# A two-layer graph kernel on one core: x's second load in two parts, three early pieces behind the first of the last four panels, XB read in place

## The chip, the cores and the metric

The kernel runs on one core of a Trainium2 chip. The metric is device time in microseconds (us). An engine is named as in the profile: PE is TensorE (PEld its weight loads), DVE is VectorE, ACT is ScalarE, POOL is GpSimd, and SP (SPq) is SyncE, whose queue issues all data transfers of this kernel.

## What is computed

x is 5120 x 64, adj is 5120 x 5120, all in float32. Cut to what matters:

```python
# layer 0
u = par_u[0]*par_u[1] * (diag_u[:, None]*x[:2048] @ W_u) + x[:2048]
i = par_i[0]*par_i[1] * (diag_i[:, None]*x[2048:] @ W_i) + x[2048:]
e = concatenate([u, i])
h = adj @ (adj.T @ e)
x = layernorm(x + layernorm(h)*gamma + beta + x)
# layer 1
XB = x @ B.T
hidden = tanh(concatenate([x, t]) @ W1 + b1)
comm = adj @ XB - sum(adj, axis=1)[:, None] * XB
x = layernorm(x + hidden @ W2 + b2 + comm)
```

So adj is multiplied three times: by its transpose (`adj.T @ e`, called Y here), by itself with Y, and once more with XB. The row sums of adj come out of the second product through a column of ones.

## The kernel before

**Layout.** adj is cut along its columns into 20 panels (`PANELS`), and a panel into 5 pieces (`CHUNKS`), each 128 partitions x 2048 floats (1 MB). `ring` in SBUF holds 4 panels (`SLOTS`), 20 pieces. A second copy of adj in row order (`adj_rows`) supplies part of the first product as "loaded" pairs of 512 KB, four to a panel (`LOADS`). The other part is "made" on the chip, three units to a panel (`MADES`): DVE turns 32x32 blocks of a piece (`turn_blocks`, L594), and DVE, ACT and POOL copy the blocks to their places (L602, L470, L404).

**Pass 1.** For each of the 20 panels PE runs the first product (L712), turns and sums Y (L753), and runs the second product of the panel before (L744) into the five PSUM banks `acc`. There are 60 made units; unit n is done when `dve_placed`, `act_placed` and `pool_placed` have reached n + 1.

**Between the passes.** The result of layer 0 is finished in six batches (`BATCHES`; the first is one tile of chunk 4, the second the rest of it, then chunks 0 to 3). For each batch, DVE takes two normalisations with the step `z + x_rows` between them (L662), where `x_rows` is 2x + beta, which POOL forms beforehand in `xrow` from a second load of x (L411, L414), in the order 4, 0, 1, 2, 3 (`CHUNK_ORDER`). PE turns the batch (`turn_x1`), ACT copies it, PE multiplies it by B (`x1_times_b`) and ACT copies the result to `xb` (L530). The first batch's work stands amid the last second products: after part 7 of 10 comes `turn_x1(0)`, after part 8 `x1_times_b(0)`.

**Pass 2.** The third product (`third_product`, L804: adj by XB, 8 matmuls for a piece) also goes by panels. The first four panels are those still in the ring; the other 16 are loaded again. SP issues the load of a piece as soon as the third product of the piece that holds its place is counted in `third_done` (`load_again`, L363 to L366). Pieces 0 and 1 of the last panel (`EARLY = 2`) are not in that stream: they are loaded into `scratch` between the passes (L357 to L361). The stream is thus 16 x 5 - 2 = 78 loads.

**Weights of the third product.** For the first panels they are read from `xb`. From the round k = 1 on POOL copies each 128 columns to `xb_stage` (L423), four panels ahead, and PE waits for `xb_staged`. Once all 12 are copied, POOL multiplies xb by the row sums in place and subtracts it from `xrow` (L431, L436); the result is the base that is added to acc at the end.

**The end.** In the last two panels (slots 2 and 3 of the last round) PE goes by pieces: slot 2's piece c, for c under `EARLY` slot 3's early piece c, and `turn_u` for the chunk before; then slot 3's other pieces. ACT copies acc with the bias (L546), `turn_u` transposes into a PSUM bank, DVE adds the base (L670) and takes the moments (L622, L626), ACT the square root (L510), DVE the reciprocal (L629), POOL subtracts and scales (L442, L447) for chunks 0 to 3, DVE for chunk 4 (L635, L640), SP stores (L381). The lines of the end that set an order:

```python
for c in range(CHUNKS):
    pe.wait_ge(landed[SLOTS - 2][c], k * 16 + 16 * (CHUNKS + 1))
    third_product(SLOTS - 2, before_last, c)
    if c < EARLY:
        pe.wait_ge(early_landed[c], 16)
        third_product(SLOTS - 1, last_panel, c, early=True)
    if 0 < c <= EARLY:
        turn_u(c - 1)
```

**Scratch.** `scratch` is 12288 floats a partition: 4 buffers of loaded pairs (0 to 4095), 2 units of turned blocks (4096 to 8191), 2 made units (8192 to 12287). Behind pass 1 `xb` is at 0, `work` and `th` at 2560, `xb_stage` at 3584, `xrow` at 4096 to 6655 (so it lies in both units of turned blocks), the small tiles of the normalisations behind it, and the two early pieces in the two made units.

Of the kernel before, what the change touches and what calls it, by code (L numbers as in the profile page):

```python
# [33 lines left out]
D = 64  # L34
N = 5120
HALVES = 2
CHUNKS = 5
# [16 lines left out]
BUFFERS = 4  # L54
# [5 lines left out]
CHUNK_ORDER = [CHUNKS - 1] + list(range(CHUNKS - 1))  # L60


BATCHES = [(CHUNKS - 1, 0, 1), (CHUNKS - 1, 1, TILES)] + [(c, 0, TILES) for c in range(CHUNKS - 1)]
NORMS = 2 * len(BATCHES)

# [22 lines left out]
BLOCKS_BEFORE_Y = 3  # L88


EARLY = 2


def gnn_kernel(nc, adj, adj_rows, x, matrices, columns, lines, out):
    with ExitStack() as ctx:
# [36 lines left out]

        def early_piece(c, f, h):

            at = early_at + c * PIECE
            tiles = scratch[:, at:at + PIECE].rearrange("p (t g j) -> p t g j", t=TILES, j=P)
            return tiles[:, :, h * HALVES + f, :]

# [20 lines left out]
        xb = scratch[:, 0:CHUNKS * BANK]  # L159
        work = scratch[:, CHUNKS * BANK:(CHUNKS + 1) * BANK]  # L160
        th = scratch[:, (CHUNKS + 1) * BANK:(CHUNKS + 2) * BANK]
        xb_stage = scratch[:, (CHUNKS + 2) * BANK:(CHUNKS + 2) * BANK + SLOTS * HALVES * D]
        xrow_at = BUFFERS * PAIR
        xrow = scratch[:, xrow_at:xrow_at + CHUNKS * BANK]
        norm_at = xrow_at + CHUNKS * BANK
        early_at = BUFFERS * PAIR + MADE_BUFFERS * UNIT

        def norm_part(n, first, width):

            at = norm_at + (n % 2) * ROWS8 * 10 + first * ROWS8  # L170
            return scratch[:, at:at + width * ROWS8]

        def stats(n):
            return norm_part(n, 0, 6)
# [32 lines left out]

        def blocks_of(v):

            at = BUFFERS * PAIR + (v % MADE_BUFFERS) * UNIT  # L210
            return scratch[:, at:at + UNIT]

        def made_unit(v):
# [29 lines left out]

        x_loaded = sem("x_loaded")
        x_again = sem("x_again")
        small_loaded = sem("small_loaded")
        landed = [[sem(f"landed_{s}_{c}") for c in range(CHUNKS)] for s in range(SLOTS)]
        early_landed = [sem(f"early_landed_{c}") for c in range(EARLY)]
# [32 lines left out]
        x1t_copied = sem("x1t_copied")  # L281
        xb_ready = sem("xb_ready")
        xb_copied = sem("xb_copied")
        xb_staged = sem("xb_staged")
        third_done = sem("third_done")
        hidden_ready = sem("hidden_ready")
        tanh_ready = sem("tanh_ready")
# [13 lines left out]
        def _(sp):  # L301
# [47 lines left out]
                round_of_loads(k)  # L349
            round_of_loads(ROUNDS - 1, last=True)  # L350

            sp.wait_ge(dve_placed, PANELS * MADES)
            sp.wait_ge(act_placed, PANELS * MADES)
            sp.wait_ge(pool_placed, PANELS * MADES)
            sp.dma_start(xrow, x).then_inc(x_again, 16)
            sp.wait_ge(made_used, PANELS * MADES)
            for c in range(EARLY):  # L357
                at = early_at + c * PIECE
                first_row = ((PANELS - SLOTS - 1) * CHUNKS + c) * P
                sp.dma_start(scratch[:, at:at + PIECE], adj[first_row:first_row + P, :]  # L360
                             ).then_inc(early_landed[c], 16)  # L361
# [23 lines left out]
        def _(pool):  # L385
# [21 lines left out]

            pool.wait_ge(pool_placed, PANELS * MADES)
            pool.wait_ge(x_again, 16)
            for n, c in enumerate(CHUNK_ORDER):  # L410
                nc.gpsimd.tensor_tensor(chunk(xrow, c), chunk(xrow, c), chunk(xrow, c),  # L411
                                        ALU.add).then_inc(x2_step, 1)
                pool.wait_ge(x2_step, 2 * n + 1)
                nc.gpsimd.tensor_tensor(rows(chunk(xrow, c)), rows(chunk(xrow, c)),  # L414
                                        beta_sb[:, :].unsqueeze(1).to_broadcast([P, ROWS8, D]),
                                        ALU.add).then_inc(x2_step, 1)

            with pool.Fori(1, CHUNKS - 1) as k:
                for slot in range(SLOTS):

                    pool.wait_ge(third_done, k * (SLOTS * CHUNKS) + (slot + 1) * CHUNKS)
                    pool.wait_ge(xb_copied, k + 3)
                    nc.gpsimd.tensor_copy(  # L423
                        xb_stage[:, slot * HALVES * D:(slot + 1) * HALVES * D],
                        xb[:, bass.ds(k * BANK + slot * HALVES * D, HALVES * D)]).then_inc(xb_staged, 1)

            pool.wait_ge(rowsum_ready, len(BATCHES))
            pool.wait_ge(x1_turned, len(BATCHES))
            pool.wait_ge(xb_staged, SLOTS * (CHUNKS - 2))
            for c in range(CHUNKS):  # L430
                nc.gpsimd.tensor_tensor(  # L431
                    rows(chunk(xb, c)), rows(chunk(xb, c)),
                    rowsum[:, c * ROWS8:(c + 1) * ROWS8].unsqueeze(2).to_broadcast([P, ROWS8, D]),
                    ALU.mult).then_inc(scaled_xb, 1)
                pool.wait_ge(scaled_xb, c + 1)
                nc.gpsimd.tensor_tensor(chunk(xrow, c), chunk(xrow, c), chunk(xb, c),  # L436
                                        ALU.subtract).then_inc(base_ready, 1)

            for c in range(CHUNKS - 1):
                n = NORMS + c  # L440
# [11 lines left out]
        def _(act):  # L452
# [88 lines left out]
            nc.scalar.activation(table_warm[:, 1:2], eps_sb[:, 0:1], ACT.Sqrt)  # L541

            for c in range(CHUNKS):
                done = 2 * (c + 1) if c < EARLY else CHUNKS + c + 1
                act.wait_ge(third_done, (PANELS - 2) * CHUNKS + done)
                nc.scalar.activation(chunk(e_ht, c), acc[:, c, :], ACT.Identity,  # L546
                                     bias=b2_sb[:, 0:1]).then_inc(ut_copied, 1)
                if c > 0:
                    square_root(NORMS + c - 1, ROWS8)
# [3 lines left out]
        def _(dve):  # L553
# [92 lines left out]
            for b, (c, t0, t1) in enumerate(BATCHES):  # L646
                tiles = (t1 - t0) * HALVES
                h_rows, z, x_rows = (a[:, t0 * P:t1 * P] for a in (bank_a, work, chunk(xrow, c)))
                dve.wait_ge(h_turned, max(b, 1))
                nc.vector.tensor_copy(rowsum[:, c * ROWS8 + t0 * HALVES:c * ROWS8 + t1 * HALVES],  # L650
                                      last_feature(h_rows)).then_inc(rowsum_ready, 1)
                dve.wait_ge(rowsum_ready, b + 1)
                nc.vector.memset(last_feature(h_rows), 0.0).then_inc(rowsum_cleared, 1)
                dve.wait_ge(rowsum_cleared, b + 1)
                inverse_deviations(h_rows, 2 * b, tiles)
                normalise(z, h_rows, 2 * b, tiles)

                nc.vector.tensor_tensor(rows(z), rows(z), gamma_sb[:, :].unsqueeze(1).to_broadcast([P, tiles, D]),
                                        ALU.mult).then_inc(gamma_step, 1)
                dve.wait_ge(gamma_step, 2 * b + 1)  # L660
                dve.wait_ge(x2_step, 2 * (CHUNK_ORDER.index(c) + 1))
                nc.vector.tensor_tensor(z, z, x_rows, ALU.add).then_inc(gamma_step, 1)  # L662
                dve.wait_ge(gamma_step, 2 * b + 2)
                inverse_deviations(z, 2 * b + 1, tiles)
                normalise(x_rows, z, 2 * b + 1, tiles)

            for c in range(CHUNKS):
                dve.wait_ge(u_turned, c + 1)
                dve.wait_ge(base_ready, c + 1)
                nc.vector.tensor_tensor(chunk(xrow, c), (bank_a, bank_v, bank_y)[c % 3][:, :], chunk(xrow, c),  # L670
                                        ALU.add).then_inc(z_ready, 1)
                dve.wait_ge(z_ready, c + 1)
                if c >= 2:
                    dve.wait_ge(z_normed, c - 1)
                inverse_deviations(chunk(xrow, c), NORMS + c, ROWS8)
# [3 lines left out]
        def _(pe):  # L679
# [193 lines left out]
                    pe.wait_ge(z_ready, c - 2)  # L873
                turn_chunk((bank_a, bank_v, bank_y)[c % 3], e_ht, c, u_turned)

            def staged(k, u):
                pe.wait_ge(xb_staged, k * SLOTS + (u + 1 - SLOTS))
                return xb_stage[:, u * HALVES * D:(u + 1) * HALVES * D]


            with pe.Fori(1, CHUNKS - 2) as k:
                for u in range(SLOTS):
                    third_of_panel(k, u, staged(k, u))

            k = CHUNKS - 2
            for u in range(SLOTS - 2):
                third_of_panel(k, u, staged(k, u))

            before_last, last_panel = staged(k, SLOTS - 2), staged(k, SLOTS - 1)
            for c in range(CHUNKS):  # L890
                pe.wait_ge(landed[SLOTS - 2][c], k * 16 + 16 * (CHUNKS + 1))
                third_product(SLOTS - 2, before_last, c)
                if c < EARLY:
                    pe.wait_ge(early_landed[c], 16)
                    third_product(SLOTS - 1, last_panel, c, early=True)
                if 0 < c <= EARLY:
                    turn_u(c - 1)
            for c in range(EARLY, CHUNKS):
                pe.wait_ge(landed[SLOTS - 1][c], k * 16 + 16 * (CHUNKS + 1))
                third_product(SLOTS - 1, last_panel, c)  # L900
                if c > EARLY:
                    turn_u(c - 1)
            turn_u(CHUNKS - 1)
# [44 lines left out]
```

## Time and profile before

| | |
|---|---|
| median of 3 runs | 614.57 us (614.3 to 614.67) |
| the profiled execution's own time | 611.49 us |
| its span in the trace | 609.7 us |
| mean granted TensorE clock | 0.982 |
| PE busy | 574.0 us (94%) |
| DVE / ACT / POOL busy | 360.7 / 265.0 / 277.7 us |
| moved by DMA | 235.36 MB, mean 386 GB/s |
| last load of pass 1's rows issued | about 361 us |
| stream of pass 2: first issue | 399.06 us |

The span runs from the first to the last instruction of the trace; the profiled execution's own time is 1.8 us longer. Times inside the trace are us from the span's start. Matmuls are pipelined and their ends are modelled, so two neighbouring PE rows may overlap by a tenth or two. In a timeline a row has its start, its length, the engine, the line, the operation, what it writes and reads, how often, and in brackets the idle time of the engine before it with what ended it.

### The profile page before, as it was taken

The numbers are of one execution on the slowest core, as the hardware profiler recorded it, in microseconds if no ns is written. First come the engines' busy times: TensorE is split into PE (matmuls) and PEld (weight loads), VectorE is DVE, ScalarE is ACT, GpSimd is POOL, SyncE is SP. The second block draws the span as 40 slices with busy tenths as digits, with TensorE's granted clock in tenths as the row PEclk, the third lists the DMA queues.
The fourth block names the chain that finished last, engine by engine and source line by source line (L and its number), as shares of the span: only waits on it lengthen the run. The fifth ranks groups of instructions, "written<-read, shape, count | busy, mean of one in ns | idle before, by whom it ended". The sixth has DMA issues, their size and how long they took to land.

```text
span 609.7 us, 10001 instructions
## 1 busy us (share of the span) xinstructions
PE 574.0 (94%) x3480; PEld 262.0 (43%) x3480; DVE 360.7 (59%) x628; ACT 265.0 (43%) x459; POOL 277.7 (46%) x408
## 2 busy tenths in 40 slices
PE   5479999999999999999999999899999999999793
PEld 5244554555454555454555545333433333333231
DVE  2999787879878788988787882457640000000036
ACT  2576675656676666667665664211121300000011
POOL 0576676667676666667666765600000000003323
PEclk9589999999999999999999999999999999999998
DMA  7999999999999999999999962379999999999992
GB/s 305 422 418 417 416 417 418 417 418 415 417 418 416 420 419 417 419 419 417 420 417 420 417 256 87 138 302 423 422 421 420 420 422 421 422 421 422 421 420 102
DMA packets 38907, 235.36 MB, mean 386 GB/s; under 512 B 4320, under 2 KB 4704, under 8 KB 15584
## 3 DMA queue, kind: packets, MB, share of 16 engines
q1 hardware_dynamic: 38880, 235.02, 93.9%
q8 instruction: 14, 0.23, 0.2%
q14 instruction: 13, 0.11, 0.0%
HBM read 233.69 MB, written 1.31 MB: 385 GB/s over the span
## 4 chain that ended last, share of the span: by engine, by line
PE 86%; DMA 9%; DVE 3%; ACT 1%; issue 0%; DVEq 0%
PE acc L744 28%; PE acc L804 24%; PE bank_a L712 15%; PE bank_v L712 13%; DMA ring<-in_adj 5%; DMA scratch<-in_adj_rows 3%; PE bank_y L753 2%; PE bank_y L691 1%; DMA ring<-in_x 1%; PE bank_v L845 1%; PE acc L684 1%; PE acc L853 1%; DVE scratch L622 1%; PE bank_v L684 1%; DVE e_ht L579 1%; DVE e_ht L574 1%
## 5 line engine op out<-in xcount | busy, mean ns | idle before, releaser
L404 POOL COPY scratch<-scratch 32x512 f32<-32x512 f32 x360 | 241.7, 672 | 130.7 <-DVE scratch L594 65.3
L470 ACT COPY scratch<-scratch 32x512 f32<-32x512 f32 x360 | 221.6, 616 | 53.8 <-PE bank_a L712 20.0
L744 PE MATMUL acc<-ring,y_sb 128*64 128x512 f32 x800 | 201.7, 593 | 0.4 <-ACT y_sb L483 0.4
L804 PE MATMUL acc<-ring,scratch 128*64 128x512 f32 x784 | 173.0, 594 | 3.6 <-DMA ring<-in_adj 3.1
L594 DVE STREAM_TRANSPOSE scratch<-ring 128x2048 f32<-128x2048 f32 x60 | 138.6, 2311 | 52.7 <-ACT scratch L470 47.9
L602 DVE COPY scratch<-scratch 32x512 f32<-32x512 f32 x240 | 160.1, 667 | 6.0 <-PE bank_a L712 3.2
L712 PE MATMUL bank_v<-scratch,e_ht 128*64 128x256 f32 x800 | 106.3, 391 | 9.5 <-DVE scratch L602 6.2
L712 PE MATMUL bank_a<-scratch,e_ht 128*64 128x256 f32 x800 | 104.8, 383 | 3.1 <-DMA scratch<-in_adj_rows 3.1
L804 PEld LDWEIGHTS acc<-ring,scratch 128*64 128x64 f32 x784 | 54.9, 137 | 114.7 <-issue 106.4
L712 PEld LDWEIGHTS bank_v<-scratch,e_ht 128*64 128x64 f32 x800 | 57.7, 141 | 75.2 <-issue 48.8
L712 PEld LDWEIGHTS bank_a<-scratch,e_ht 128*64 128x64 f32 x800 | 56.7, 138 | 70.0 <-issue 51.1
L670 DVE TENSOR_TENSOR scratch<-bank_a,scratch 128x512 f32<-128x512 f32 x2 | 1.3, 671 | 137.3 <-PE bank_a L684 137.3
L423 POOL COPY scratch<-scratch 128x128 f32 x12 | 3.5, 292 | 162.7 <-PE acc L804 162.7
L744 PEld LDWEIGHTS acc<-ring,y_sb 128*64 128x64 f32 x800 | 57.2, 137 | 40.2 <-issue 14.8
L546 ACT ACTIVATE e_ht<-acc,columns_sb 128x512 f32<-128x512 f32 x5 | 3.4, 683 | 105.5 <-PE acc L804 105.5
L510 ACT ACTIVATE scratch<-scratch,eps_sb 128x8 f32<-128x8 f32 (+2 forms) x17 | 5.1, 300 | 38.0 <-DVE scratch L626 38.0
L478 ACT COPY yt_sb<-bank_a 128x256 f32<-128x256 f32 x10 | 3.7, 372 | 36.2 <-PE bank_a L712 36.2
L478 ACT COPY yt_sb<-bank_v 128x256 f32<-128x256 f32 x10 | 3.7, 372 | 28.1 <-PE bank_v L712 28.1
L650 DVE COPY rowsum<-bank_a 128x8 f32<-128x8 f32 (+2 forms) x6 | 1.0, 164 | 25.0 <-PE bank_a L684 25.0
L442 POOL TENSOR_TENSOR scratch<-scratch 128x512 f32<-128x512 f32 x4 | 4.2, 1047 | 23.5 <-DVE scratch L626 23.5
L483 ACT COPY y_sb<-bank_y 128x126 f32<-128x126 f32 x20 | 5.3, 263 | 20.9 <-PE bank_y L753 20.9
L753 PEld LDWEIGHTS bank_y<-stacked,yt_sb 128*128 128x128 f32 x80 | 10.8, 196 | 8.2 <-issue 8.2
(67 smaller groups left out, 202.0 us busy)
## 6 DMA issues: line engine op xcount, KB each, us to landing
ring<-in_adj SPq DMA_DIRECT2D x178, 1024.0 KB, 14.0
scratch<-in_adj_rows SPq DMA_DIRECT2D x80, 512.0 KB, 11.0
scratch<-in_adj SPq DMA_DIRECT2D x2, 1024.0 KB, 5.8
ring<-in_x SPq DMA_DIRECT2D x1, 1280.0 KB, 5.5
scratch<-in_x SPq DMA_DIRECT2D x1, 1280.0 KB, 5.4
out_rows<-scratch SPq DMA_DIRECT2D x5, 256.0 KB, 2.0
columns_sb<-in_columns SPq DMA_DIRECT2D x1, 181.5 KB, 5.3
ring<-in_matrices SPq DMA_DIRECT2D x1, 128.0 KB, 5.4
```

What stands on the lines that cost most here:

```text
L404: last = nc.gpsimd.tensor_copy(quadrant_column(made_unit(n), r, q), quadrant_column(blocks_of(n), q, r))
L470: last = nc.scalar.copy(quadrant_column(made_unit(n), r, q), quadrant_column(blocks_of(n), q, r))
L478: nc.scalar.copy(yt_sb[:, :], yt_ps(parity)).then_inc(yt_copied, 1)
L574: nc.vector.tensor_tensor(rows(chunk(e_ht, c)), rows(acc[:, c, :]), scale[:, c * ROWS8:(c + 1) * ROWS8].unsqueeze(2).to_broadcast([P, ROWS ...
L579: nc.vector.tensor_tensor(chunk(e_ht, c), chunk(e_ht, c), chunk(x_front, c), ALU.add).then_inc(e_ready, 1)
L594: nc.vector.transpose(blocks_of(n), panel_unit(u, MADE[v])).then_inc(blocks_turned, 1)
L602: last = nc.vector.tensor_copy(quadrant_column(made_unit(n), r, q), quadrant_column(blocks_of(n), q, r))
L684: last = pe.transpose(bank[:, t * P:(t + 1) * P], tile[:, at:at + P], ident[:, :])
L712: last = pe.matmul(yt_ps(u)[h * D:(h + 1) * D, :], e_tile(c, t + i, h), pair[:, at:at + HALVES * P], start=start and i == 0, stop=stop and ...
L744: last = pe.matmul(acc[h * D:(h + 1) * D, c, :], y_sb[:, f * D:(f + 1) * D], piece(u, c, f, h), start=first and f == 0, stop=False, skip_g ...
L753: last = pe.matmul(y_ps[:, f * D:(f + 1) * D], yt_sb[:, f * P:(f + 1) * P], stacked[:, :], start=True, stop=True)
L804: last = pe.matmul(acc[h * D:(h + 1) * D, c, :], weights[:, f * D:(f + 1) * D], early_piece(c, f, h) if early else piece(u, c, f, h), star ...
```

## The change

`scratch` is laid out anew. The turned blocks of made unit v go to the other of their two places, so that unit 58's are the upper and unit 59's (the last) the lower ones. `xrow` moves to 5632 to 8191: its chunk 0 lies in the lower unit, chunks 1 to 4 fill the upper. x's second load is in two: chunks 1 to 4 once unit 58 is placed (59 counted), chunk 0 once unit 59 is. POOL forms 2x + beta in the order 4, 1, 2, 3, 0 (`DOUBLED`). The small tiles of the normalisations move to `yt_sb`.

A third early piece (`EARLY = 3`) is loaded to 3584 to 5631, when the last loaded pair of pass 1 has been used (`rows_used`); it is issued ahead of the two others. The stream of pass 2 is 16 x 5 - 3 = 77 loads. PE uses the three early pieces behind slot 0 of the last round, all together, and not in the last two panels.

`xb_stage` and its 12 copies are gone: PE reads its weights from `xb` in every round. For that, PE's loop over k = 1, 2 is a Python loop, written out. POOL forms the base between the passes: when all of `xb` is copied and the four panels of chunk 4's weights are through, it writes each product to chunk 4's place in `xb` and subtracts it from `xrow`, one chunk after the other.

```diff
+DOUBLED = [CHUNKS - 1] + list(range(1, CHUNKS - 1)) + [0]
-EARLY = 2
+EARLY = 3
...
-            at = early_at + c * PIECE
+            at = early_at[c]
...
-        xb_stage = scratch[:, (CHUNKS + 2) * BANK:(CHUNKS + 2) * BANK + SLOTS * HALVES * D]
-        xrow_at = BUFFERS * PAIR
+        xrow_at = BUFFERS * PAIR + UNIT - BANK
         xrow = scratch[:, xrow_at:xrow_at + CHUNKS * BANK]
-        norm_at = xrow_at + CHUNKS * BANK
-        early_at = BUFFERS * PAIR + MADE_BUFFERS * UNIT
+        early_at = [BUFFERS * PAIR + (MADE_BUFFERS + v) * UNIT for v in range(MADE_BUFFERS)] + [(CHUNKS + 2) * BANK]
 
         def norm_part(n, first, width):
 
-            at = norm_at + (n % 2) * ROWS8 * 10 + first * ROWS8
-            return scratch[:, at:at + width * ROWS8]
+            at = (n % 2) * ROWS8 * 10 + first * ROWS8
+            return yt_sb[:, at:at + width * ROWS8]
...
         def blocks_of(v):
 
-            at = BUFFERS * PAIR + (v % MADE_BUFFERS) * UNIT
+            at = BUFFERS * PAIR + ((v + 1) % MADE_BUFFERS) * UNIT
...
+            sp.wait_ge(dve_placed, PANELS * MADES - 1)
+            sp.wait_ge(act_placed, PANELS * MADES - 1)
+            sp.wait_ge(pool_placed, PANELS * MADES - 1)
+            sp.dma_start(xrow[:, BANK:], x[:, BANK:]).then_inc(x_again, 16)
             sp.wait_ge(dve_placed, PANELS * MADES)
             sp.wait_ge(act_placed, PANELS * MADES)
             sp.wait_ge(pool_placed, PANELS * MADES)
-            sp.dma_start(xrow, x).then_inc(x_again, 16)
-            sp.wait_ge(made_used, PANELS * MADES)
-            for c in range(EARLY):
-                at = early_at + c * PIECE
+            sp.dma_start(xrow[:, 0:BANK], x[:, 0:BANK]).then_inc(x_first_again, 16)
+            sp.wait_ge(rows_used, PANELS * LOADS)
+            for c in [EARLY - 1] + list(range(EARLY - 1)):
+                if c == 0:
+                    sp.wait_ge(made_used, PANELS * MADES)
+                at = early_at[c]
...
-            for n, c in enumerate(CHUNK_ORDER):
+            for n, c in enumerate(DOUBLED):
+                if c == 0:
+                    pool.wait_ge(x_first_again, 16)
...
-            with pool.Fori(1, CHUNKS - 1) as k:
-                for slot in range(SLOTS):
-
-                    pool.wait_ge(third_done, k * (SLOTS * CHUNKS) + (slot + 1) * CHUNKS)
-                    pool.wait_ge(xb_copied, k + 3)
-                    nc.gpsimd.tensor_copy(
-                        xb_stage[:, slot * HALVES * D:(slot + 1) * HALVES * D],
-                        xb[:, bass.ds(k * BANK + slot * HALVES * D, HALVES * D)]).then_inc(xb_staged, 1)
-
             pool.wait_ge(rowsum_ready, len(BATCHES))
             pool.wait_ge(x1_turned, len(BATCHES))
-            pool.wait_ge(xb_staged, SLOTS * (CHUNKS - 2))
-            for c in range(CHUNKS):
+            pool.wait_ge(xb_copied, len(BATCHES))
+            pool.wait_ge(third_done, SLOTS * CHUNKS)
+            for n, c in enumerate(CHUNK_ORDER):
+
+                product = chunk(xb, CHUNK_ORDER[0])
                 nc.gpsimd.tensor_tensor(
-                    rows(chunk(xb, c)), rows(chunk(xb, c)),
+                    rows(product), rows(chunk(xb, c)),
                     rowsum[:, c * ROWS8:(c + 1) * ROWS8].unsqueeze(2).to_broadcast([P, ROWS8, D]),
                     ALU.mult).then_inc(scaled_xb, 1)
-                pool.wait_ge(scaled_xb, c + 1)
-                nc.gpsimd.tensor_tensor(chunk(xrow, c), chunk(xrow, c), chunk(xb, c),
+                pool.wait_ge(scaled_xb, n + 1)
+                nc.gpsimd.tensor_tensor(chunk(xrow, c), chunk(xrow, c), product,
                                         ALU.subtract).then_inc(base_ready, 1)
+                pool.wait_ge(base_ready, n + 1)
...
-                done = 2 * (c + 1) if c < EARLY else CHUNKS + c + 1
-                act.wait_ge(third_done, (PANELS - 2) * CHUNKS + done)
+                panel = PANELS - 2 if c < EARLY else PANELS - 1
+                act.wait_ge(third_done, panel * CHUNKS + (EARLY if c < EARLY else 0) + c + 1)
...
-                dve.wait_ge(x2_step, 2 * (CHUNK_ORDER.index(c) + 1))
+                dve.wait_ge(x2_step, 2 * (DOUBLED.index(c) + 1))
...
-                dve.wait_ge(base_ready, c + 1)
+                dve.wait_ge(base_ready, CHUNKS)
...
-            with pe.Fori(1, CHUNKS - 2) as k:
+            for k in range(1, CHUNKS - 2):
                 for u in range(SLOTS):
-                    third_of_panel(k, u, staged(k, u))
+                    third_of_panel(k, u, xb_of(k, u))
+
 
             k = CHUNKS - 2
-            for u in range(SLOTS - 2):
-                third_of_panel(k, u, staged(k, u))
-
-            before_last, last_panel = staged(k, SLOTS - 2), staged(k, SLOTS - 1)
+            third_of_panel(k, 0, xb_of(k, 0))
+            for c in range(EARLY):
+                pe.wait_ge(early_landed[c], 16)
+                third_product(SLOTS - 1, xb_of(k, SLOTS - 1), c, early=True)
+            third_of_panel(k, 1, xb_of(k, 1))
+
             for c in range(CHUNKS):
                 pe.wait_ge(landed[SLOTS - 2][c], k * 16 + 16 * (CHUNKS + 1))
-                third_product(SLOTS - 2, before_last, c)
-                if c < EARLY:
-                    pe.wait_ge(early_landed[c], 16)
-                    third_product(SLOTS - 1, last_panel, c, early=True)
+                third_product(SLOTS - 2, xb_of(k, SLOTS - 2), c)
                 if 0 < c <= EARLY:
                     turn_u(c - 1)
```

## Rows read from the trace of the kernel before

**Rows 1.** The page, DMA rate in GB/s in 40 equal slices.
```profile
GB/s 305 422 418 417 416 417 418 417 418 415 417 418 416 420 419 417 419 419 417 420 417 420 417 256 87 138 302 423 422 421 420 420 422 421 422 421 422 421 420 102
```
**Rows 2.** Windows, pass 2: stretch, its length, busy us, clock, DMA share, GB/s.
```profile
399.00:549.00 150.00, 147.91 (x705) 52.85 (x703) 36.12 (x186) 17.44 (x32) 2.92 (x10) 1.00 1.01 417
...
564.00:580.00 16.00, 12.93 (x56) 3.48 (x54) 0.00 (x0) 0.00 (x0) 6.05 (x6) 1.00 1.01 420
```
**Rows 3.** Timeline of PE, the last panels: third products, turns, waits.
```profile
579.20 1.94 PE L804 MATMUL acc<-ring,scratch 128*64 128x512 f32 x8 [0.63 <-DMA ring<-in_adj]
...
586.81 1.94 PE L804 MATMUL acc<-ring,scratch 128*64 128x512 f32 x8
...
589.26 7.09 PE L804 MATMUL acc<-ring,scratch 128*64 128x512 f32 x32
596.28 0.66 PE L684 MATMUL bank_y<-ident,e_ht 128*128 128x128 f32 x4
596.87 1.94 PE L804 MATMUL acc<-ring,scratch 128*64 128x512 f32 x8
```
**Rows 4.** Timeline of the weight loads, the wait for the last piece but one.
```profile
594.34 0.27 PEld L804 LDWEIGHTS acc<-ring,scratch 128*64 128x64 f32 x4 [0.59 <-DMA ring<-in_adj]
```
**Rows 5.** Timeline of DVE at the end: the base added to chunks 2 and 3.
```profile
596.97 0.69 DVE L670 TENSOR_TENSOR scratch<-bank_y,scratch 128x512 f32<-128x512 f32 x1 [1.18 <-PE bank_y L684]
...
599.98 0.65 DVE L670 TENSOR_TENSOR scratch<-bank_a,scratch 128x512 f32<-128x512 f32 x1
```
**Rows 6.** Timeline of PE between the passes.
```profile
388.19 4.51 PE L744 MATMUL acc<-ring,y_sb 128*64 128x512 f32 x20
...
394.36 0.33 PE L684 MATMUL bank_v<-ident,scratch 128*128 128x128 f32 x1 [1.66 <-DVE scratch L640]
...
396.96 1.46 PE L804 MATMUL acc<-ring,scratch 128*64 128x512 f32 x6
```
**Rows 7.** Timeline of DVE between the passes, the first batch.
```profile
390.02 0.90 DVE L640 TENSOR_TENSOR scratch<-scratch 128x128 f32<-128x128 f32 x1
...
390.96 1.31 DVE L658 TENSOR_TENSOR scratch<-scratch,lines_sb 128x128 f32<-128x128 f32 x1
...
392.63 0.35 DVE L622 BATCH_NORM_STATS2 scratch<-scratch 128x6 f32<-128x64 f32 x2
...
394.01 0.29 DVE L640 TENSOR_TENSOR scratch<-scratch 128x128 f32<-128x128 f32 x1
394.34 0.16 DVE L650 COPY rowsum<-bank_a 128x6 f32<-128x6 f32 x1
```
**Rows 8.** Timeline of POOL, first and last two of the ten L411/L414; first base step.
```profile
380.36 1.04 POOL L411 TENSOR_TENSOR scratch<-scratch 128x512 f32<-128x512 f32 x1 [5.63 <-DMA scratch<-in_x]
...
389.74 1.04 POOL L411 TENSOR_TENSOR scratch<-scratch 128x512 f32<-128x512 f32 x1
390.85 1.27 POOL L414 TENSOR_TENSOR scratch<-scratch,lines_sb 128x512 f32<-128x512 f32 x1
...
558.50 1.04 POOL L431 TENSOR_TENSOR scratch<-scratch,rowsum 128x512 f32<-128x512 f32 x1 [0.17 <-POOL scratch L423]
```
**Rows 9.** Timeline of SP's queue, the issues between the passes and the stream.
```profile
374.82 0.33 SPq L355 DMA_DIRECT2D scratch<-in_x  x1
382.26 0.80 SPq L360 DMA_DIRECT2D scratch<-in_adj  x2
399.06 169.95 SPq L309 DMA_DIRECT2D ring<-in_adj  x78
```
**Rows 10.** Timeline of ACT: the end of made unit 58's placing.
```profile
367.76 1.87 ACT L470 COPY scratch<-scratch 32x512 f32<-32x512 f32 x3
```
**Rows 11.** Source line L360: the two early pieces, issue to landing.
```profile
DMA to landing us min/median/max: 4.8/5.8/6.9
```
**Rows 12.** Timelines of DVE and ACT: the last batch's end.
```profile
448.96 0.69 DVE L640 TENSOR_TENSOR scratch<-scratch 128x512 f32<-128x512 f32 x1
...
452.99 0.58 ACT L530 COPY scratch<-bank_y 128x512 f32<-128x512 f32 x1 [1.25 <-PE bank_y L691]
```

More of the change, by code:

```diff
@@ L245, in gnn_kernel @@
         x_again = sem("x_again")
+        x_first_again = sem("x_first_again")
         small_loaded = sem("small_loaded")
@@ L283, in gnn_kernel @@
         xb_copied = sem("xb_copied")
-        xb_staged = sem("xb_staged")
         third_done = sem("third_done")
@@ L874, in turn_u @@
                 turn_chunk((bank_a, bank_v, bank_y)[c % 3], e_ht, c, u_turned)
-            def staged(k, u):
-                pe.wait_ge(xb_staged, k * SLOTS + (u + 1 - SLOTS))
-                return xb_stage[:, u * HALVES * D:(u + 1) * HALVES * D]
-            with pe.Fori(1, CHUNKS - 2) as k:
+            for k in range(1, CHUNKS - 2):
                 for u in range(SLOTS):
-                    third_of_panel(k, u, staged(k, u))
+                    third_of_panel(k, u, xb_of(k, u))
             k = CHUNKS - 2
-            for u in range(SLOTS - 2):
-                third_of_panel(k, u, staged(k, u))
-            before_last, last_panel = staged(k, SLOTS - 2), staged(k, SLOTS - 1)
+            third_of_panel(k, 0, xb_of(k, 0))
[3 more added lines that the diff above has]
+            third_of_panel(k, 1, xb_of(k, 1))
             for c in range(CHUNKS):
                 pe.wait_ge(landed[SLOTS - 2][c], k * 16 + 16 * (CHUNKS + 1))
-                third_product(SLOTS - 2, before_last, c)
-                if c < EARLY:
-                    pe.wait_ge(early_landed[c], 16)
-                    third_product(SLOTS - 1, last_panel, c, early=True)
+                third_product(SLOTS - 2, xb_of(k, SLOTS - 2), c)
                 if 0 < c <= EARLY:
@@ L899, in _ @@
                 pe.wait_ge(landed[SLOTS - 1][c], k * 16 + 16 * (CHUNKS + 1))
-                third_product(SLOTS - 1, last_panel, c)
+                third_product(SLOTS - 1, xb_of(k, SLOTS - 1), c)
                 if c > EARLY:
```

## The prediction, made before the changed kernel was run

> **What bounds the kernel now.** I read the page's rate line first. DMA moves some 420 GB/s in nearly every slice; the one hole is around slices 24 to 27, between the passes [rows 1]. Then the windows of pass 2: from 399 to 549 both PE (147.91 of 150 us) and DMA are full; from 564 to 580 PE has 3.07 us idle and DMA none [rows 2]. So pass 2 is a stream of loads that starts at 399.06 [rows 9], PE works through what the ring holds until it has caught up, and from then on the landings set the time. The PE timeline shows it: the product of slot 2's first piece, 71st of the 78 loads, waits for its landing at 579.20, and the last two pieces' products wait for theirs at 594.34 and 596.87 [rows 3, 4]. The spacing is (596.87 - 579.20)/7 = 2.52 us a piece, against some 1.72 us of PE (32 matmuls in 7.09 us with the tail of the last) [rows 3].
>
> Behind it the end is a chain on DVE: it adds the base for chunk 2 at 596.97, for chunk 3 at 599.98 [rows 5], 3.01 us a chunk, and the span ends at 609.7. And the start of the stream hangs on the first third product, whose first batch is finished by DVE while PE waits 1.66 us for it, at 394.36 [rows 6].
>
> So three things can move the end: when the stream starts, how many loads it has, how many chunks DVE has left when the last piece lands.
>
> **Part 1, the start of the stream.** DVE's first batch (128 columns) has two steps at 390.02 and 390.96 that take 0.90 and 1.31 us; the same form takes 0.29 at 394.01 and the next begins 0.33 after it [rows 7]. The two long ones end at 390.92 and 392.27; POOL's last two of the ten 2x + beta steps end at 390.78 and 392.12 [rows 7, 8]. Each DVE step ends 0.14 or 0.15 us behind a POOL step, so I read it as DVE held until POOL is through. Three steps took 392.63 - 390.02 = 2.61 us; at 0.33 each they take 0.99: 1.62 us less, if POOL is done by 390.02.
>
> Is it? x's load was issued at 374.82, once unit 59 was placed [rows 9]. Now chunks 1 to 4 are asked for when unit 58 is placed, ACT's part of which ends at 367.76 + 1.87 = 369.63 [rows 10]. A 1 MB transfer into an idle queue took 4.8 us [rows 11], and DMA is nearly idle there [rows 1], so they land at about 374.6. POOL is busy with unit 59 until close to 374.82 and begins at once, not at 380.36. Its ten steps run for 392.12 - 380.36 = 11.76 us [rows 8]: done at 386.6, before DVE's chain. The bounds: if the load takes 6.9 us, the longer of those two [rows 11], POOL ends at 388.5, still 1.5 us early. Chunk 0's load, 256 KB, goes out at 374.8 and is used by the last two steps at 384; if it took those 6.9 us it would land at 381.7. It costs nothing.
>
> Would another engine hold the batch? PE's five parts of second product before `turn_x1(0)` end at 388.19 + 4.51 = 392.70; DVE's freed time for the turn is 394.36 - 1.62 = 392.74 [rows 6]. PE stays just ahead. Everything behind (ACT's copies, times B, the first third product) hangs on that turn and moves by the same amount, and with it the stream's first issue. Bounds 0 (not a port, or something else takes the place) and 1.66 (PE's whole wait); I take 1.6 us.
>
> The Trainium skill, "SBUF — State Buffer", section "SBUF: two separate sides", says that DVE operations with two SBUF inputs and GpSimd operations take a shared port pair as an exclusive lock for the whole instruction, and the loser fully blocks. By that rule the whole excess of both steps goes away, as the rows give it. The same rule speaks against moving POOL work under DVE work; by it the new place of the base has to be free of DVE steps, which the next part reads from rows.
>
> **Part 2, POOL's base and the copies.** Gone are 12 copies off PE's path. The base (ten steps, about 11.8 us by the like row at 558.50 and the ten above [rows 8]) moves behind the last `xb` copy, 452.99 + 0.58 = 453.57; DVE's last step of the batches ends at 449.65 [rows 12] and DVE next works at the very end. So it runs from 453.6 to 465.4 beside nothing it can hold: 0 us. If the cover were gone, each DVE step under it would cost up to about 1 us, as in part 1. `base_ready` for all five is met 120 us before its first wait. The small tiles in `yt_sb` keep the same operations: 0. PE without `xb_staged` waits: 0, since those copies ran four panels ahead.
>
> **Part 3, one load less.** The third early piece is issued on `rows_used`, some microseconds ahead of the two others at 382.26 [rows 9], and falls into the hole of rows 1; even at 6.9 us apiece behind each other all three are in before 399, where the stream begins. That costs 0. The stream has 77 loads: its last lands one spacing earlier, 596.87 - 594.34 = 2.53 us [rows 3, 4]. Lower bound 0, if PE is what ends last; upper 2.6.
>
> **Part 4, PE's order, and whether PE can follow.** PE now does three early products (3 x 1.72 = 5.2 us) behind slot 0 of the last round, where before it started to wait. In windows from 564 to 580 it had 3.07 us idle [rows 2]. In times of before: slot 0's last piece is the 65th load, six spacings ahead of the 71st, so it lands at 579.2 - 15.1 = 564.1 and its product ends at 565.9, the early ones at 571.1. Slot 1's five pieces land from 566.6 on, all in time, and their products end at 579.7; slot 2's first piece has landed by 579.2, so PE is 0.5 us late. Its next product, without a turn behind the first, catches up, and from there each piece costs product plus turn, 589.26 - 586.81 = 2.45 us [rows 3], just under the 2.52 of a landing. The last two pieces have no other work between them. So PE waits for the last piece again, and the end is set by it. The reserve: from slot 1's first product to the last piece's PE has 8.6 + 8.6 + 3 x 0.73 + 1.7 = 21.1 us of work and, from 571.1 to 594.3, 23.2 us of time. 2.1 us of lateness is absorbed.
>
> **Part 5, DVE's chain.** Before, the last piece but one landed at 594.3, its product ran, `turn_u(2)` followed and DVE began chunk 2 at 596.97, with three chunks to go [rows 3 to 5]. Now what lands at that time is the last piece. Its product is followed by `turn_u(3)`, and DVE begins chunk 3 at 596.9 or so, with two to go. Chunks 0 to 2 have to be out of its way. Slot 2's second piece lands at 581.7, its product ends at 583.5, the turn of chunk 0 at 584.2; the others follow 2.5 us apart, and DVE at 3.0 us each has done three by 593.3. ACT has chunk 3's copy ahead of chunk 2's root: the product before it ends near 593.5, so DVE's last step for chunk 2 comes near 595. It is free by then. So chunk 3 begins at 596.9, not 599.98: 3.1 us earlier. This is parts 3 and 5 together: 2.53 from the load, the other 0.5 from DVE not being behind.
>
> **The sum.** 1.6 + 3.1 = 4.7 us. The profiled execution: 611.49 - 4.7 = 606.8, its span 605.0. The median of the runs shown is 3.1 us above the profiled execution; taking the same off it: 614.57 - 4.7 = 609.9 us.
>
> **Rivals.**
> *A: the start does not move.* For it: DVE's two slow steps could be slow for another reason, and PE is only 0.04 us ahead. Against: they end with POOL's steps, twice. The gain is part 5 alone: 614.57 - 3.1 = 611.5.
> *B: PE ends last.* If PE is over 2.1 us later than I count, the end is PE's: for it, PE is late at slot 2's first piece in my count, and from then gains almost nothing; against, two places in the last two panels give 0.8 each. With the load's 2.5 us lost and the start kept: 614.57 - 1.6 to - 2.2, about 612.7.
> *C: slower, by instruction fetch.* PE's loop is written out, which adds 4 x 5 x 8 matmuls and as many weight loads while the data queue is full. If a fetch made PE stand still, the first 2.1 us are absorbed, the next 4.7 eat the gain; beyond 6.8 us of standing it is slower, and a stall of 10 us gives 614.57 + 3.2 = 617.8. Against: PE has only 2.1 us idle from 399 to 549 [rows 2], and the code of its first eight panels there was straight-line before too. The Trainium skill, "Runtime: NRT & Kernel Launch", section "Instruction fetch mechanics", says that straight code is prefetched and its page crossings are mostly hidden; by it this rival is worth nothing.
> *D: nothing changes*, because the stream runs at a lower rate with what was moved. Against: its bytes only shrink. 614.5.
>
> **Chances.** Forecast 0.76 (its own range 609.2 to 610.8, from the start's 0.8 to 1.7 and the tail's 2.8 to 3.6); A 0.09; B 0.07; C 0.04; D 0.04. The range takes in the forecast and A: 609.0 to 611.7. A measurement of this kernel can tell about 0.2%, 1.2 us: forecast, A and B are faster by more (0.92), D is the same, C slower.
>
> **What would show it.** In the timeline from 374 to 399: x's load in two issues near 369.7 and 374.9, POOL's ten steps from 374.8, both DVE steps at 0.3 us, PE without its 1.66 us wait, the stream's first issue at 397.4 with 77 loads. At the end: PE busy without waits through the early products, the last piece's product waiting for DMA near 592.7, DVE's chunk 3 at 595.3. The forecast is wrong if DVE's steps stay long with POOL idle, if PE's last products follow each other without a wait for DMA, if PE stands in the written-out rounds, or if a chunk before 3 keeps DVE past 595.

## The result, and the profile after

Six runs of the changed kernel have a median of 608.97 us (607.66 to 609.96), six of the kernel before 614.23 us (613.07 to 614.67). The ratio is 0.9919, 95% interval 0.9906 to 0.9933: 5.0 us faster, where 4.7 were forecast. (The forecast's time, 609.9 us, stood on the first three runs of the kernel before; the same ratio on their 614.57 us gives 609.6. The median itself, 608.97, lies at the lower edge of the forecast's range, which begins at 609.0.) The profiled execution took 608.93 us, its span is 607.0 us.

Between the two profiled executions only 2.6 us lie. Part of the difference to the medians can be placed: the changed kernel's profiled execution is 1.70 us behind at the last second products (389.89 against 388.19 [rows 6]), and it was 1.69 us behind already when unit 59 was placed (376.51 against 374.82 [rows 9]), ahead of all the steps whose time was forecast to change. So I read each profile from its own marks: the start of those products (A), the stream's first issue (B), the start of the last piece's product (C), the span's end (D).

Around A to B, the timeline of PE in the changed kernel (start, length, engine, line, operation, idle before it) answers to [rows 6]:
```profile
389.89 4.51 PE L750 MATMUL acc<-ring,y_sb 128*64 128x512 f32 x20
...
394.43 0.33 PE L690 MATMUL bank_v<-ident,scratch 128*128 128x128 f32 x1
...
397.02 3.17 PE L810 MATMUL acc<-ring,scratch 128*64 128x512 f32 x14
```
DVE in the same stretch answers to [rows 7]:
```profile
391.72 0.29 DVE L646 TENSOR_TENSOR scratch<-scratch,yt_sb 128x128 f32<-128x128 f32 x1
392.05 0.29 DVE L664 TENSOR_TENSOR scratch<-scratch,lines_sb 128x128 f32<-128x128 f32 x1
392.37 0.29 DVE L668 TENSOR_TENSOR scratch<-scratch 128x128 f32<-128x128 f32 x1
392.69 0.35 DVE L628 BATCH_NORM_STATS2 yt_sb<-scratch 128x6 f32<-128x64 f32 x2
```
The three steps take 0.97 us and not 2.61, and the turn has no wait in front of it. POOL and SP answer to [rows 8, 9]:
```profile
376.51 1.04 POOL L422 TENSOR_TENSOR scratch<-scratch 128x512 f32<-128x512 f32 x1
...
387.02 1.27 POOL L425 TENSOR_TENSOR scratch<-scratch,lines_sb 128x512 f32<-128x512 f32 x1
...
453.87 1.04 POOL L436 TENSOR_TENSOR scratch<-scratch,rowsum 128x512 f32<-128x512 f32 x1 [65.58 <-ACT scratch L536]
```
```profile
371.39 0.33 SPq L358 DMA_DIRECT2D scratch<-in_x  x1
376.51 0.33 SPq L362 DMA_DIRECT2D scratch<-in_x  x1
380.51 4.25 SPq L369 DMA_DIRECT2D scratch<-in_adj  x3
399.12 171.91 SPq L312 DMA_DIRECT2D ring<-in_adj  x77
```
x's chunks 1 to 4 are asked for 5.1 us before unit 59 is placed; POOL begins with no wait and ends at 388.29, 3.4 us ahead of DVE's first step that it could hold. At the end PE and DVE answer to [rows 3, 5]:
```profile
566.73 5.32 PE L810 MATMUL acc<-scratch 128*64 128x512 f32 x24
571.88 12.39 PE L810 MATMUL acc<-ring,scratch 128*64 128x512 f32 x56
...
592.26 1.94 PE L810 MATMUL acc<-ring,scratch 128*64 128x512 f32 x8 [0.55 <-DMA ring<-in_adj]
594.69 1.94 PE L810 MATMUL acc<-ring,scratch 128*64 128x512 f32 x8 [0.49 <-DMA ring<-in_adj]
596.56 0.66 PE L690 MATMUL bank_a<-ident,e_ht 128*128 128x128 f32 x4
```
```profile
590.92 0.65 DVE L676 TENSOR_TENSOR scratch<-bank_y,scratch 128x512 f32<-128x512 f32 x1
...
597.25 0.69 DVE L676 TENSOR_TENSOR scratch<-bank_a,scratch 128x512 f32<-128x512 f32 x1 [1.89 <-PE bank_a L690]
...
600.25 0.65 DVE L676 TENSOR_TENSOR scratch<-bank_v,scratch 128x512 f32<-128x512 f32 x1
```
PE does the three early products at 566.73 and then seven more in one go, and still waits for the last two pieces. DVE adds chunk 2 at 590.92; it stands idle for 1.89 us ahead of chunk 3, which it adds at 597.25.

### The profile page after: what moved, and what is told of

Same layout as the page of the kernel before. It is cut to its first block, busy times and chain, and to the rows that moved or that the text cites. A ratio compares the mean times of both kernels' runs of the same rounds, so it can differ in the third digit from the quotient of the medians.

```text
span 607.0 us, 9928 instructions
## 1 busy us (share of the span) xinstructions
PE 573.1 (94%) x3480; PEld 261.0 (43%) x3480; DVE 359.8 (59%) x628; ACT 264.9 (44%) x459; POOL 274.8 (45%) x396
## 4 chain that ended last, share of the span: by engine, by line
PE 83%; DMA 14%; DVE 2%; ACT 1%; issue 0%; DVEq 0%
PE acc L750 28%; PE acc L810 20%; PE bank_a L718 15%; PE bank_v L718 13%; DMA ring<-in_adj 9%; DMA scratch<-in_adj_rows 4%; PE bank_y L759 2%; PE bank_y L697 1%; DMA ring<-in_x 1%; PE bank_v L851 1%; PE acc L859 1%; PE acc L690 1%; DVE e_ht L585 1%; PE bank_v L690 1%; DVE e_ht L580 1%; ACT e_ht L532 0%
## 5 line engine op out<-in xcount | busy, mean ns | idle before, releaser
L810 PE MATMUL acc<-ring,scratch 128*64 128x512 f32 x776 | 170.8, 594 | 1.8 <-DMA ring<-in_adj 1.2
L448 POOL TENSOR_TENSOR scratch<-scratch,yt_sb 128x512 f32<-128x512 f32 x4 | 4.2, 1049 | 126.3 <-DVE yt_sb L632 126.3
L436 POOL TENSOR_TENSOR scratch<-scratch,rowsum 128x512 f32<-128x512 f32 x5 | 5.2, 1043 | 65.9 <-ACT scratch L536 65.6
L516 ACT ACTIVATE yt_sb<-yt_sb,eps_sb 128x8 f32<-128x8 f32 (+2 forms) x17 | 5.1, 300 | 36.4 <-DVE yt_sb L632 36.3
```

The costliest lines, as they stand in the source:

```text
L810: last = pe.matmul(acc[h * D:(h + 1) * D, c, :], weights[:, f * D:(f + 1) * D], early_piece(c, f, h) if early else piece(u, c, f, h), star ...
```

## Experiments

Ratios are to runs of the kernel before beside them, with 95% intervals. "Stream" is B to C.

**The changed kernel again.** 

> The changed kernel once more, beside the kernel before and the parts. Theory: 4.7 us faster than before (start of the stream 1.6, tail 3.1), that is a ratio near 0.992. Rival, that the first result is mostly the spread between executions: anything from 2.5 to 6 us.

0.9917 (0.9898 to 0.9936); 609.3 against 614.11 us. The gain repeats.

**x's second load alone.**
```diff
 # before, plus: DOUBLED, blocks_of, xrow, norm_part in yt_sb, and
+            sp.dma_start(xrow[:, BANK:], x[:, BANK:]).then_inc(x_again, 16)
...
+            sp.dma_start(xrow[:, 0:BANK], x[:, 0:BANK]).then_inc(x_first_again, 16)
```


> The kernel before with x's load in two, the order DOUBLED, the new places in scratch and the small tiles in yt_sb, and nothing else: two early pieces, copies to xb_stage, base late. Theory (POOL's steps hold DVE's first batch): PE's wait for turn_x1(0) goes, both long DVE steps fall to 0.3 us, everything behind is 1.6 us earlier, 1.6 us faster (ratio 0.9973). Rival (the start does not carry to the end, since the stream's rate decides): steps shorter, time the same within 0.3 us.

0.9968 (0.9953 to 0.9983): 2.0 us faster. The three DVE steps take 0.29 us each, A to B is 9.23 us against 10.87 before. The rival (no more than 0.3 us, a ratio of 0.9995 or above) falls: it lies outside the interval.

**XB in place and the early base alone.**
```diff
-            with pe.Fori(1, CHUNKS - 2) as k:
+            for k in range(1, CHUNKS - 2):
                 for u in range(SLOTS):
-                    third_of_panel(k, u, staged(k, u))
+                    third_of_panel(k, u, xb_of(k, u))
 # and the base between the passes, as in the change
```


> The kernel before with XB read in place, PE's loop written out and the base formed between the passes, and nothing else. Theory: 0 us, since all of it lies beside PE's work and the loads. Rival (instruction fetch of the written-out rounds): PE stands in the rounds k = 1, 2 and the time is longer by more than 1 us. Second rival (fewer waits help PE): up to 1 us faster.

0.9998 (0.9983 to 1.0012). The first rival falls: 1 us of standing would be 1.0016. The second isn't excluded by the interval, whose lower end is 1.0 us; but the trace shows nothing for either. From 440 to 556 PE is busy for 115.09 of 116 us in this run and in the kernel before alike. Its timeline of DVE keeps the held steps, since x's load was not touched:
```profile
392.47 0.90 DVE L632 TENSOR_TENSOR scratch<-scratch 128x128 f32<-128x128 f32 x1
393.40 1.32 DVE L650 TENSOR_TENSOR scratch<-scratch,lines_sb 128x128 f32<-128x128 f32 x1
```

**Two early pieces.**
```diff
-EARLY = 3
+EARLY = 2
```


> The changed kernel with two early pieces and not three: the stream has 78 loads again; the order (early pieces behind slot 0 of the last round) stays. Theory: the last piece lands one spacing later and DVE has three chunks to go when the last piece but one has landed, so only the start's 1.6 us is left of the gain (ratio 0.9973), 3.1 us slower than the changed kernel. Rival (the order alone brings something, because PE gets through its last panels earlier): 2.2 to 3 us of gain are left.

0.9965 (0.9950 to 0.9979): 2.1 us of gain left, as in the run with x's load alone. The rival's 2.2 to 3 us lie in the interval too; the marks speak against it. A to B is 9.22 us, B to C 199.1 us and C to D 12.9 us: the whole gain is in A to B, and the order by itself shows none. The changed kernel's two ratios, 0.9919 and 0.9917, average 0.9918; so the third piece with the shorter chain is worth 0.9965 - 0.9918 = 0.0047, 2.9 us.

**x in one load.**
```diff
-            sp.dma_start(xrow[:, 0:BANK], x[:, 0:BANK]).then_inc(x_first_again, 16)
+            sp.dma_start(xrow, x).then_inc(x_again, 16)
 # and no earlier load of chunks 1 to 4
```


> The changed kernel with x's second load in one, issued when unit 59 is placed; all else as changed. Theory: POOL starts its ten steps some 5.5 us after unit 59 is placed, its last two again lie over DVE's first batch, PE waits 1.6 us for turn_x1(0), and the kernel is 1.6 us slower than the changed one (ratio to before 0.9945). Rival (DVE's long steps had to do with the place of xrow or of the small tiles): the steps stay at 0.3 us although POOL works beside them.

0.9933 (0.9910 to 0.9957): 0.9 us above the changed kernel, with an interval that holds 1.6 and also 0. The trace decides: with xrow and the small tiles in their new places the wait is back, A to B is 401.35 - 390.46 = 10.89 us, and POOL and DVE lie over each other as before.
```profile
392.02 1.04 POOL L415 TENSOR_TENSOR scratch<-scratch 128x512 f32<-128x512 f32 x1
392.29 0.92 DVE L639 TENSOR_TENSOR scratch<-scratch,yt_sb 128x128 f32<-128x128 f32 x1
393.13 1.27 POOL L418 TENSOR_TENSOR scratch<-scratch,lines_sb 128x512 f32<-128x512 f32 x1
393.24 1.32 DVE L657 TENSOR_TENSOR scratch<-scratch,lines_sb 128x128 f32<-128x128 f32 x1
```

**Ten more POOL steps.**
```diff
+            pool.wait_ge(rows_used, PANELS * LOADS)   # ahead of 2x + beta
...
+            for n in range(10):
+                nc.gpsimd.tensor_tensor(th, th, th, ALU.add).then_inc(pool_extra, 1)
+                pool.wait_ge(pool_extra, n + 1)
```


> The changed kernel with ten more POOL steps (each adds a 128x512 tile that is in use for nothing to itself, two SBUF inputs, 1.04 us) right behind 2x + beta, so that POOL is busy from about 388 to 400, over all of DVE's first batch. The output is not touched. Theory (each DVE step with two SBUF inputs waits for POOL's running step to end, steps that read PSUM or one SBUF input don't): about five such steps of the first batch take 0.9 to 1.1 us each and not 0.3, turn_x1(0) comes 3 to 4 us later, and the time is that much above the changed kernel (ratio to before about 0.998). Rival (bandwidth shared in proportion): all DVE steps a little longer, 1 us or less in all.

1.0014 (1.0000 to 1.0028): 5.9 us above the changed kernel, more than expected. The edit's wait for `rows_used` moves POOL's first step from 376.51 in the changed kernel to 380.56, so 2x + beta itself ends at 392.33 and the ten steps begin at 392.29. Five DVE steps are held, the first by the last step of 2x + beta, four by the added ones; they take 0.86, 1.01, 1.08, 1.11 and 1.08 us:
```profile
391.32 0.27 DVE L647 TENSOR_TENSOR scratch<-bank_a,yt_sb 128x128 f32<-128x128 f32 x1
391.62 0.86 DVE L652 TENSOR_TENSOR scratch<-scratch,yt_sb 128x128 f32<-128x128 f32 x1
392.52 1.01 DVE L670 TENSOR_TENSOR scratch<-scratch,lines_sb 128x128 f32<-128x128 f32 x1
393.57 1.08 DVE L674 TENSOR_TENSOR scratch<-scratch 128x128 f32<-128x128 f32 x1
394.68 0.35 DVE L634 BATCH_NORM_STATS2 yt_sb<-scratch 128x6 f32<-128x64 f32 x2
...
395.77 1.11 DVE L647 TENSOR_TENSOR scratch<-scratch,yt_sb 128x128 f32<-128x128 f32 x1
396.91 1.08 DVE L652 TENSOR_TENSOR scratch<-scratch,yt_sb 128x128 f32<-128x128 f32 x1
```
The step whose large input lies in PSUM (0.27) and the statistics (0.35), which read one tile, are not, under the same POOL work. The turn comes 8.26 us behind A and not 4.54, 3.7 us later, inside the 3 to 4 expected. The rest is PE's clock. Its timeline and windows (the column ahead of the DMA share is the granted clock) show it:
```profile
398.05 0.33 PE L696 MATMUL bank_v<-ident,scratch 128*128 128x128 f32 x1 [3.75 <-DVE scratch L652]
398.31 1.82 PE L756 MATMUL acc<-ring,y_sb 128*64 128x512 f32 x4
400.07 0.80 PE L703 MATMUL bank_y<-columns_sb,e_ht 128*128 128x128 f32 x2
400.79 1.62 PE L756 MATMUL acc<-ring,y_sb 128*64 128x512 f32 x4
```
```profile
396.00:398.00 2.00, 0.00 (x0) 0.00 (x0) 1.96 (x2) 0.00 (x0) 1.84 (x3) 1.00 0.00 0
398.00:399.00 1.00, 0.95 (x3) 0.34 (x5) 0.86 (x7) 0.58 (x2) 0.96 (x1) 0.76 0.00 0
399.00:400.00 1.00, 1.00 (x4) 0.00 (x0) 0.76 (x8) 0.17 (x1) 0.96 (x1) 0.50 0.00 0
```
Behind 3.75 us in which PE did nothing it runs at 1.2 GHz from about 398.5 to about 401.9; the same two parts of the second product take 1.08 us each in the changed kernel. From the turn to the first third product it is 4.19 us (398.05 to 402.24) against 2.59 (394.43 to 397.02). A to B is 14.55 us against 9.23: 5.3 us, 3.7 of DVE and 1.6 of the clock. The other 0.6 us of the 5.9 are not placed; they lie within the intervals.

**The early products amid the last two panels.**
```diff
                 third_product(SLOTS - 2, xb_of(k, SLOTS - 2), c)
+                if c < EARLY:
+                    pe.wait_ge(early_landed[c], 16)
+                    third_product(SLOTS - 1, xb_of(k, SLOTS - 1), c, early=True)
 # not behind slot 0 any more; ACT's waits go with it
```


> The changed kernel with three early pieces, used amid the last two panels as before the change (an early product behind each of slot 2's first three). Theory: PE waits for landings up to slot 2's first piece and then has three more products, so it ends 2.3 us later than in the changed kernel: the load saved is nearly all lost, the time is 2.3 us above the changed kernel (ratio to before 0.9955), and PE's last products follow without a wait for DMA. Rival (the saved load counts whatever PE's order): same time as the changed kernel.

0.9967 (0.9950 to 0.9983): 3.0 us above the changed kernel, with an interval that holds the expected 2.3; the saved load is lost. PE has no wait behind 579.47, slot 2's first piece, and its last three products follow each other:
```profile
579.47 1.94 PE L810 MATMUL acc<-ring,scratch 128*64 128x512 f32 x8 [0.56 <-DMA ring<-in_adj]
581.24 1.89 PE L810 MATMUL acc<-scratch 128*64 128x512 f32 x8
...
593.70 5.37 PE L810 MATMUL acc<-ring,scratch 128*64 128x512 f32 x24
599.00 0.66 PE L690 MATMUL bank_a<-ident,e_ht 128*128 128x128 f32 x4
```

**Chunk 3 finished a piece earlier.**
```diff
+LAST_PIECES = [(SLOTS - 2, c) for c in range(CHUNKS - 1)] + [(SLOTS - 1, 3), (SLOTS - 2, 4), (SLOTS - 1, 4)]
...
+            for n, (u, c) in enumerate(LAST_PIECES):   # the loads in this order too
+                pe.wait_ge(landed[u][c], k * 16 + 16 * (CHUNKS + 1))
+                third_product(u, xb_of(k, u), c)
+                if n in (1, 2, 3, 5):
+                    turn_u((0, 0, 1, 2, 0, 3)[n])
```


> The changed kernel with the last loads and products in another order: slot 3's piece 3 ahead of slot 2's piece 4, and chunk 3 turned behind slot 2's piece 4. Theory (behind the last landing DVE's chain of two chunks sets the end): DVE takes chunk 3 before the last piece is through, only chunk 4 is left behind it, and its add begins at turn_u(4), 2.1 us earlier than in the changed kernel (600.25 to 598.1 in its trace): ratio to before 0.988. Rival (DVE is still busy with chunk 2, or PE falls behind with product plus turn): 1 us or less.

0.9884 (0.9859 to 0.9909), 606.78 us: 2.1 us below the changed kernel, as expected. The interval's upper end is 0.6 us below the changed kernel, so the ratio alone does not exclude the rival. In the trace, B to D is 206.3 us against 207.6 to 208.7 in the three profiles of the changed kernel, and DVE has chunk 3 behind it when chunk 4 arrives, 1.6 us earlier behind B than in the changed kernel (199.5 against 201.1 us):
```profile
595.19 0.69 DVE L678 TENSOR_TENSOR scratch<-bank_a,scratch 128x512 f32<-128x512 f32 x1 [1.60 <-PE bank_a L692]
598.50 0.69 DVE L678 TENSOR_TENSOR scratch<-bank_v,scratch 128x512 f32<-128x512 f32 x1 [0.22 <-PE bank_v L692]
```

**Both kernels profiled again.** 

> The kernel before, profiled again. In the first profile the last piece's product began 197.8 us after the stream's first issue; in the three profiles of other kernels with 78 loads it was 198.9 to 199.2 us. Theory (the stream's length varies by about 1 us between executions, and the first profile of the kernel before was a short one): 198 to 199.5 us here. Rival (something in the three kernels makes the stream longer): 197.8 again.

> The kernel before, a third profile, with the same question: 198 to 199.5 us from the first issue to the last product by the spread between executions, 197.8 by the rival.

> The changed kernel, a third profile: 195.3 to 196.6 us from the stream's first issue to the last piece's product, as in the five profiles with 77 loads so far; PE without a wait for turn_x1(0).

The kernel before: 598.48 - 400.25 = 198.2 us and 599.62 - 400.74 = 198.9 us. The changed one: 596.00 - 399.63 = 196.4 us. The first profile's 197.8 us is the shortest of six with 78 loads, and the same kernel gave 198.9, so the spread explains it.

## Why the prediction was right, point by point

| | before, three profiles | changed, three profiles | gain | forecast |
|---|---|---|---|---|
| A to B | 10.87, 10.87, 10.79 | 9.23, 9.25, 9.25 | 1.6 us | 1.6 us |
| B to C, all profiles but that of the early products amid the last panels | 198.7 (six with 78 loads, 197.8 to 199.2) | 196.0 (six with 77, 195.3 to 196.6) | 2.7 us | 2.5 us |
| C to D | 12.8 to 12.9 | 12.3 | 0.5 us | 0.5 us |

The sum is 4.8 us, against 4.7 forecast and 5.0 measured.

- *The start.* Held steps, their end at POOL's, PE's wait: shown by taking POOL's overlap away (x's load alone), giving it back in the new layout (x in one load) and making it longer. The Trainium skill, "SBUF — State Buffer", section "SBUF: two separate sides", says that a DVE operation with two SBUF inputs and a GpSimd operation that reads SBUF lock the port pair that they share: whichever starts first has it for its whole instruction, and the other fully blocks. The trace agrees for DVE behind POOL: 0.29 became 0.86 to 1.11 us for these steps alone. PE followed without delay, as counted; in the changed kernel DVE's last step of the batch ends at 394.37 and PE's fifth part at 394.40, so a still faster DVE would bring nothing here.
- *The base, the copies, the written-out loop: 0.* Measured as 0.9998. Rival C is out. POOL's base began at 453.87, 4.2 us behind DVE's last batch step.
- *One load less, in the hole.* The third piece cost nothing between the passes: A to B with three early pieces (9.23 to 9.25) is that with two (9.22). B to C gave 2.7 us. But the prediction misread what ended it in the kernel before. It had the last two pieces' products wait for their landings, and took the spacing of the loads from them. PE's timeline of that kernel has no gap from slot 2's first piece at 579.20 to the last piece's product at 596.87; between the lines of [rows 3] stand
```profile
580.94 1.92 PE L804 MATMUL acc<-scratch 128*64 128x512 f32 x8
582.66 1.92 PE L804 MATMUL acc<-ring,scratch 128*64 128x512 f32 x8
584.37 1.92 PE L804 MATMUL acc<-scratch 128*64 128x512 f32 x8
586.22 0.66 PE L684 MATMUL bank_a<-ident,e_ht 128*128 128x128 f32 x4
...
588.67 0.66 PE L684 MATMUL bank_v<-ident,e_ht 128*128 128x128 f32 x4
```
The nine products and three turns from 579.20 to 596.87 take 17.66 or 17.67 us in all five profiles with 78 loads and the old order: it is PE's own work, which happens to last as long as seven loads. The last piece's product begins 0.59 us behind the turn ahead of it, as at 586.81 and 589.26, so no wait shows there. The last but one piece held a weight load up ([rows 4]), in three of the five, but not PE: PE and the stream were level. So the term reads: from the 71st landing on, the old order takes 17.7 us of PE; the new one ends with the 77th landing, six spacings later. A spacing is 2.48 us where PE waits for every landing ((579.20 - 566.80)/5) and 2.52 from there to 594.34, which makes 14.9 to 15.1 us and a gain of 2.5 to 2.8 us, by this estimate; 2.53 was forecast, 2.7 measured.
- *PE's order.* Without it the saved load is lost, and the misread rows say why: in the old order the same nine products stand between slot 2's first landing and the last product with two early pieces as with three, and B to C is 198.8 us. A shorter stream helps only if PE's work behind that piece gets shorter too. The reserve, estimated at 2.1 us, was smaller and enough: counted the same way it is 594.69 - 571.88 = 22.8 us of time for 21.1 us of work, 1.7 us, and PE waited 0.55 and 0.49 us for the last two pieces. PE had no wait at slot 2's first piece, as forecast; by how much it was late there no row tells.
- *DVE's chain.* The 0.5 us beyond the load came, as C to D. That chunk 3 has its own turn in the chain is what the last reordering used.

So the mechanism of the start, PE's order and DVE's chain were right as forecast; that the load's term came out within 0.2 us, though it was read from products that PE's own work had timed, owes something to the tie between PE and the stream.

What the forecast did not see is the spread along the kernel: the marks of one execution lie 1 to 2 us from those of another (A at 388.19, 389.38 and 389.95 in the kernel before), so the two first profiles alone would have said 2.6 us. Whether the new layout moves A by some tenths stays open: four profiles with the old one average 389.5, nine with the new 389.8, within spreads of 2.4 and 1.5 us. The timed gains of x's load alone and of two early pieces (2.0 and 2.1) lie above 1.6; their intervals hold it. All marks that the prediction named came 1.6 to 2.0 us later than it said, mostly by this spread (the stream's first issue at 399.12 and not 397.4, DVE's chunk 3 at 597.25 and not 595.3).

## What to carry to other kernels

When a stream of loads sets a stage's time, three things count: its first issue, its length, and what is left to do behind its last landing; the gains add up if PE's order lets it wait for the last piece. Before taking a load away, see whether the engine has gaps between its last products: where it has none, its own work is a limit as well, and both have to get shorter. Look for the work that sits behind the last landing and could be done before it: the order of the last three pieces gave 2.1 us, where the saved load with its shorter chain gave 2.9. POOL work beside a short DVE chain is not free, even if neither waits for the other in the program: look for steps of one form with two lengths.

## What the runs showed of the hardware

A wait of 1.66 us of PE left its granted clock at 1.00 (in windows of the kernel before from 391 to 399); one of 3.75 us was followed by 3.4 us at 0.5 (1.2 GHz), which began 0.5 us after PE had taken up its work again and made a 3.7 us delay cost 5.3. The other find is how selective the hold is: under the same running POOL steps, a DVE step with its large input in PSUM kept its 0.27 us and one with both in SBUF took up to 1.11.
